# Reordering the entries of all five engines' instruction lists in a fused patch-embedding, attention and feed-forward kernel

## The chip, the cores and the metric

The kernel runs on one core of a Trainium2 chip. The metric is the device time of one execution in microseconds (us). TensorE is called PE here, VectorE DVE, ScalarE ACT, GpSimd POOL and SyncE SP, as the profile names them; PEld is PE's weight load.

## The reference

32 images of 3x224x224 and 32 texts of 128x192 go in. What is computed, with D = 192:

```python
loc  = dwconv(gelu(conv(x, pl_w, stride=16)))         # local branch, layer L
g    = gelu(conv(wavelet_packet(x), pg_w1))           # global branch
g    = gelu(dwconv(g)); glob = conv(g, pg_w2)         # layers G and W2
h    = (1 - gate) * loc + gate * glob                 # "mix"
h    = relu(dwconv(h)); h = relu(dwconv(h))           # layers F1 and F2
h    = dwconv(loc + h)                                # layer F3
t    = layernorm(tokens of h) * ln_g + ln_b; t = concat(cls, t, txt)      # 325 tokens an image
t    = t + attention(layernorm(t))                    # three MLPs, masked scores, layer norm of the result
t    = t + ffn(layernorm(t))                          # two products with rounded inputs and ternary weights
```

`dwconv` is a depthwise 3x3 convolution followed by a 192x192 product. The feed-forward part scales each token by its RMS norm and the weights `g_in`, rounds it to whole steps of its own scale, multiplies (192 to 1024), gates, scales by `g_out`, rounds again and multiplies (512 to 192).

## The kernel before, in words

The images are worked through in 16 pairs. A pair goes through a pipeline seven turns deep: in turn `it`, pair `it-1` is embedded, `it-2` runs layers G, L and F1's sums, `it-3` layers F1 to F3, `it-4` the MLPs of the attention, `it-5` and `it-6` scores, mixed values and the feed-forward part. Each engine has its own list: a function `turn` that is called for every turn, with a `fill` before and a `drain` behind. The entries of the lists are small functions (one to twelve instructions), written in an order by hand, and each engine executes its list strictly in that order. Between engines there are only semaphores: an entry begins with the waits for what it reads and for the buffers that it overwrites. So the lists' order alone decides when something runs; there is no scheduler.

The entries that the change and the prediction speak of:

- `taps` (DVE, L2264 and L2274): one of nine multiply-adds of a depthwise layer, 128x406, running sum in PSUM (`bank`), the ninth into `accA`. Nine of a layer depend on each other in a row.
- `products` (ACT, L1301) and `sum_products` (POOL, L3565 to L3583): the same nine taps for the remaining 64 channels, nine products on ACT, five additions on POOL (0 to 4: three of 128x392, two of 128x196), the last into `accB`. Layers F1 to F3 share the buffer `prod`, G and L share `early`: ACT's first product of F1 waits for POOL's addition 4 of F3.
- `token_scale_0` (DVE, L2393): mean and variance of the tokens; `token_root` (POOL, L3652 and L3542): from the variance an inverse root, one small multiply-add and one power, 128x6.
- `token_gain` (DVE, L2405): the product with the token weights, `w_g = (h2 - mean) * g_in`, five instructions of 128x192 a turn; `h2`, `g_in` and `w_g` all lie in SBUF. It is written in two entries, tiles 0 to 2 and tiles 3 to 4. `token_scale_1` (L2414) takes the largest value of each token from it, `token_scale_2` (L2427 to L2433) makes the scale `sm`, for which it needs `token_root`.
- `round_tokens` (ACT, L1347) rounds `w_g` with that scale, PE transposes it (`rounded_token_transposes`, L713), ACT copies it (`rounded_tokens`, L1367), PE multiplies (`ffn_in`, L724), ACT takes the tanh (`gate_tanh`, L1373), DVE gates (`gated` L2537, `lifted` L2557), POOL scales (`hidden_scale`, L3549) and takes a root (`hidden_root`, L3554 and L3542), DVE finds the scale (`hidden_round` 0 to 4), ACT rounds, PE transposes (`rounded_hidden_transposes`, L734) and multiplies (`ffn_out`, L744).
- `keys_out` (ACT, L1262) empties one of the two banks that PE's `mlp_half(.., 'kw2', ..)` (L617 and L618) and `values` (L645, L649) need next.
- `mix` (DVE, L2284 and L2286), `finished` (DVE, L2547, the output), `embed_chunk` (PE, L575).

The lines behind `token_gain` and `token_root`, in short:

```python
def token_gain(f, par, tiles):
    ...
    for n in tiles:
        done = v.scalar_tensor_tensor(w_g[0:m, n, :], joint(f, par, n), mv_f[0:m, n, 0:1],
                                      row("g_in", m), ALU.subtract, ALU.mult)
def token_root(f, par):
    pool.wait_ge(f1s, f * F1_STEPS + 2)      # token_scale_0 is done
    ...
    g.tensor_scalar(c1, mv_f[:, :, 1], 1.0 + RMS_EPS, RMS_EPS * LN_EPS, ALU.mult, ALU.add).then_inc(rs_f, 1)
    pool.wait_ge(rs_f, f + 1)
    root(c1).then_inc(rr_f, 1)
```

Of the kernel before, what the change touches and what calls it, by code (L numbers as in the profile page):

```python
# [145 lines left out]
def build(nc, xt, txt, cls, squares, f3w, v2w, plw, w1w, haar, cols, broads, gout, win, wout, mask,  # L146
          ident, out):
    ctx = ExitStack()
    with ctx:
# [396 lines left out]
        def _(pe):  # L546
# [293 lines left out]
            def turn(it, par, on):  # L840
# [4 lines left out]
                if on[5]:  # L845
                    values(it - 5, False)
                if on[7]:
                    rounded_hidden_transposes(*last_tile(it - 7))
# [4 lines left out]
                if on[2]:  # L853
                    if first(it - 2):
                        weight_totals()
                if on[6]:
                    if it - 6 in LEFT:
                        ffn_in(it - 6, 5)
# [18 lines left out]
                if on[2]:  # L877
                    if first(it - 2):
                        query_key_weights()
# [12 lines left out]
                if on[6]:  # L892
                    if it - 6 in LEFT:
                        rounded_token_transposes(it - 6, 5)
                    ffn_out(it - 6, 1)
                    if it - 6 in LEFT:
                        rounded_hidden_transposes(it - 6, 4)
# [10 lines left out]
                if on[6]:  # L908
                    if it - 6 in LEFT:
                        ffn_out(it - 6, 4)  # L910
                if on[4]:
                    transposes(it - 4, 0)
                    transposes(it - 4, 1)
                if on[6]:
                    rounded_hidden_transposes(it - 6, 2)
                if on[1]:
                    embed_chunk(it - 1, EMB_BB, range(4, 6))
                if on[6]:
                    ffn_out(it - 6, 2)
                if on[4]:  # L920
                    transposes(it - 4, 2)
                if on[3]:
                    layer_F2(it - 3)
                if on[4]:
                    mlp_wide(it - 4, 'qw1', U_Q1, xT)
                if on[6]:
                    rounded_token_transposes(it - 6, 4)
                if on[1]:
# [9 lines left out]
                if on[4]:  # L938
                    mlp_half(it - 4, 'kw1', U_K1, xT)
                if on[2]:  # L940
# [3 lines left out]
                if on[6]:  # L944
                    rounded_hidden_transposes(it - 6, 3)
                if on[1]:
                    embed_chunk(it - 1, EMB_GA, range(4, 6))
                if on[4]:
                    mlp_half(it - 4, 'vw1', U_V1, xT)
                if on[6]:  # L950
# [10 lines left out]
            def fill():  # L961
# [16 lines left out]
                embed_chunk(1, EMB_GA, range(0, 2))  # L978
                embed_chunk(1, EMB_GA, range(2, 4))
                query_key_weights()  # L980
                embed_chunk(1, EMB_GA, range(4, 6))

            def drain():
# [10 lines left out]
                rounded_hidden_transposes(11, 0)  # L994
                layer_F1(14)
                embed_chunk(15, EMB_LA, range(4, 6))
                mixed_values(12, 0)
                mixed_values(12, 1)
                first_busy(2)
                ffn_out(11, 0)  # L1000
                keep_busy(2)
                mixed_values(12, 2)
                keep_busy(1)
                rounded_token_transposes(11, 2)
                layer_G(15)
                keep_busy(1)
                transposes(13, 0)
                keep_busy(1)
                transposes(13, 1)
# [9 lines left out]
                keep_busy(1)  # L1019
                keep_busy(1)  # L1020
                rounded_token_transposes(11, 3)
                ffn_in(11, 3)
                mlp_wide(13, 'kw1', U_K1, xT)
                rounded_hidden_transposes(11, 2)
# [7 lines left out]
                layer_F3(14)  # L1032
                rounded_hidden_transposes(11, 3)
                mlp_wide(13, 'kw2', U_K2, hk)
                ffn_out(11, 3)
                mlp_half(13, 'kw2', U_K2, hk)
                rounded_token_transposes(11, 5)
                values(13, False)
# [5 lines left out]
                ffn_out(11, 4)  # L1044
                rounded_token_transposes(12, 0)
                mixed_values(13, 0)
                ffn_in(12, 0)
                mixed_values(13, 1)
                keep_busy(1)
                mixed_values(13, 2)  # L1050
# [3074 lines left out]
```

## Time and profile before

| | |
|---|---|
| time, median of 3 runs | 1116.88 us (1113.99 to 1118.11) |
| the profiled execution | 1116.41 us, span 1114.6 us, so 1.8 us lie around the span |
| PE busy | 1031.4 us, 93% |
| DVE busy | 1002.5 us, 90% |
| ACT busy | 876.7 us, 79% |
| POOL busy | 787.0 us, 71% |
| DMA | 41.14 MB, mean 37 GB/s |

The span has three parts: the fill, to about 190 us; turns that repeat each other, to about 870 us; the drain. Busy time is the time in which an engine has an instruction in flight. DVE's instructions overlap a little (the next one starts some 0.1 us before the one before it has ended), so what an instruction costs DVE is the distance to the next start.

### The profile page before, as it was taken

The numbers are of one execution on the slowest core, as the hardware profiler recorded it, in microseconds if no ns is written. First come the engines' busy times: TensorE is split into PE (matmuls) and PEld (weight loads), VectorE is DVE, ScalarE is ACT, GpSimd is POOL, SyncE is SP. The second block draws the span as 40 slices with busy tenths as digits, with TensorE's granted clock in tenths as the row PEclk, the third lists the DMA queues.
The fourth block names the chain that finished last, engine by engine and source line by source line (L and its number), as shares of the span: only waits on it lengthen the run. The fifth ranks groups of instructions, "written<-read, shape, count | busy, mean of one in ns | idle before, by whom it ended". The sixth has DMA issues, their size and how long they took to land.

```text
span 1114.6 us, 19153 instructions
## 1 busy us (share of the span) xinstructions
PE 1031.4 (93%) x5694; PEld 708.2 (64%) x5694; DVE 1002.5 (90%) x2859; ACT 876.7 (79%) x2167; POOL 787.0 (71%) x919
## 2 busy tenths in 40 slices
PE   5897999999999999999999999999999999888965
PEld 4675576766667585767667585767666676555622
DVE  0879778999999999999999999999999999888796
ACT  3646767897979798888979797988979787957545
POOL 4346577878777787877787787878787868674444
PEclk9989999999999999999999999999999999998988
DMA  9111010101010010101010010101010000000000
GB/s 351 51 44 44 1 52 10 48 13 56 5 48 25 21 51 21 52 17 55 7 62 5 24 48 21 52 17 55 13 56 5 24 9 17 12 17 17 16 13 23
DMA packets 23686, 41.14 MB, mean 37 GB/s; under 512 B 3648, under 2 KB 20384, under 8 KB 21280
## 3 DMA queue, kind: packets, MB, share of 16 engines
q1 hardware_dynamic: 23584, 39.93, 10.6%
q8 instruction: 46, 0.75, 0.3%
q14 instruction: 56, 0.46, 0.1%
HBM read 31.02 MB, written 7.99 MB: 35 GB/s over the span
## 4 chain that ended last, share of the span: by engine, by line
PE 48%; DVE 30%; ACT 12%; issue 6%; POOL 2%; DMA 0%; SPq 0%; DVEq 0%; POOLq 0%; ACTq 0%
PE bank L575 11%; DVE bank L2274 8%; PE bank L724 4%; DVE w_g L2405 3%; PE bank L553 3%; PE bank L554 2%; PE bank L666 2%; PE bank L607 2%; DVE y_f L2557 2%; PE bank L662 2%; ACT prod L1301 2%; ACT th L1373 1%; PE bank L618 1%; ACT xh L1315 1%; PE bank L744 1%
## 5 line engine op out<-in xcount | busy, mean ns | idle before, releaser
L2274 DVE SCALAR_TENSOR_TENSOR bank<-padA,c_col,bank 128x406 f32<-128x406 f32 x560 | 358.1, 639 | 9.0
L575 PE MATMUL bank<-x_sb,w_emb 128*128 128x392 f32 x576 | 219.3, 509 | 6.3 <-ACT padA L1249 4.0
L1301 ACT ACTIVATE prod<-padB,c_col 128x196 f32<-128x196 f32 x432 | 178.5, 449 | 7.2 <-POOL accB L3583 3.2
L575 PEld LDWEIGHTS bank<-x_sb,w_emb 128*128 128x128 f32 x576 | 100.8, 192 | 62.9 <-issue 11.8
L1301 ACT ACTIVATE early<-padB,c_col 128x196 f32<-128x196 f32 x288 | 119.9, 450 | 3.5 <-POOL accB L3583 3.5
L3549 POOL TENSOR_TENSOR yg<-y_f,c_gout 128x512 f32<-128x512 f32 (+2 forms) x73 | 92.9, 1272 | 30.7 <-DVE y_f L2557 21.5
L3565 POOL TENSOR_TENSOR prod<-prod 128x392 f32<-128x392 f32 x48 | 48.9, 1018 | 45.1 <-ACT prod L1301 43.8
L724 PE MATMUL bank<-w_in,xq 128*128 128x512 bf16 (+2 forms) x292 | 76.7, 386 | 3.6 <-ACT xq L1367 3.5
L3565 POOL TENSOR_TENSOR early<-early 128x392 f32<-128x392 f32 x32 | 32.6, 1019 | 57.5 <-ACT early L1301 57.5
L553 PE MATMUL bank<-accA,w_sq 128*128 128x196 f32 x256 | 66.5, 341 | 6.8 <-issue 3.6
L1373 ACT ACTIVATE th<-bank,sm 128x512 f32<-128x512 f32 (+2 forms) x73 | 50.0, 684 | 26.6 <-PE bank L724 25.2
L2264 DVE TENSOR_SCALAR bank<-padA,c_col 128x406 f32<-128x406 f32 x80 | 51.0, 638 | 18.3 <-ACT padA L1249 15.6
L607 PE MATMUL bank<-xT,w_sq 128*128 128x325 f32 x192 | 62.2, 444 | 2.7 <-ACT xT L1268 2.4
L554 PE MATMUL bank<-accB,w_sq 128*128 128x196 f32 x256 | 64.1, 332 | 0.0
L1315 ACT ACTIVATE xh<-h_sb,nm_a,rs_a 128x192 f32<-128x192 f32 (+1 forms) x144 | 59.9, 485 | 0.9 <-POOL nm_a L3590 0.9
L1353 ACT ACTIVATE r<-yg,s 128x512 f32<-128x512 f32 (+2 forms) x73 | 52.2, 715 | 10.5 <-DVE s L2236 10.3
L1378 ACT ACTIVATE sq_f<-y_f,sm 128x512 f32<-128x512 f32 (+2 forms) x73 | 52.5, 719 | 5.8 <-DVE y_f L2557 5.7
L3618 POOL TENSOR_TENSOR y_sb<-y_sb,c_row 128x1152 f32<-128x1152 f32 x14 | 36.9, 2634 | 27.8 <-ACT y_sb L1324 27.8
L1361 ACT ACTIVATE yq<-bank 128x512 bf16<-128x512 f16 (+2 forms) x73 | 42.9, 588 | 15.2 <-PE bank L734 14.9
L2537 DVE SCALAR_TENSOR_TENSOR ya<-th,bank 128x512 f32<-128x512 f32 (+2 forms) x73 | 49.9, 684 | 5.5 <-ACT th L1373 4.8
L3568 POOL TENSOR_TENSOR prod<-prod 128x392 f32<-128x392 f32 x48 | 50.0, 1042 | 6.1 <-ACT prod L1301 6.0
L553 PEld LDWEIGHTS bank<-accA,w_sq 128*128 128x128 f32 x256 | 44.8, 192 | 14.0 <-issue 7.8
(320 smaller groups left out, 3021.9 us busy)
## 6 DMA issues: line engine op xcount, KB each, us to landing
x_sb<-xt SPq DMA_DIRECT2D x16, 1176.0 KB, 5.2
out<-o_sb SPq DMA_DIRECT2D x64, 96.0 KB, 1.6
w_sq<-squares SPq DMA_DIRECT2D x1, 3840.0 KB, 15.8
h_sb<-txt SPq DMA_DIRECT2D x32, 51.8 KB
out<-o_sb SPq DMA_DIRECT2D x32, 48.0 KB, 2.0
h_sb<-txt SPq DMA_DIRECT2D x32, 44.2 KB
w_in<-win SPq DMA_DIRECT2D x1, 1024.0 KB, 17.9
h<-h SPq DMA_DIRECT2D x16, 48.0 KB, 1.9
```

What stands on the lines that cost most here:

```text
L553: mm(dstA[img], w[:, AA, :], chunks[img], start=True, stop=False)
L554: done = mm(dstA[img], w[:, B0A + img, :], chunks[2], start=False, stop=True)
L575: done = mm(pE[:, 0:2 * N_PATCH], w_emb[:, k, m, :], x_sb[:, k, :], start=k == 0, stop=k == KC - 1)
L607: mm(dst[c], w[:, AA, :], src[:, c, :], start=True, stop=False)
L724: done = mm(dst[0:m, :], xqs[s][:, c, 0:m], w_in[:, c, half * HID:(half + 1) * HID], start=c == 0, stop=c == 1)
L1301: made = go(grid(prod[ACC[s] ^ 1][:, k, :]), tap_view(padB[min(s, 2)], SIDE, k), ACT.Copy, scale=tapcol(s, 1, k))
L1315: done = go(xh[0:m, t, at:at + hi - lo], h_sb[0:m, n, lo:hi], ACT.Identity, bias=nm_a[0:m, n:n + 1], scale=rs_a[0:m, n:n + 1])
L1373: go(ths[s][0:m, :], gts[s][0:m, :], ACT.Tanh, scale=sm[par][0:m, 2, n:n + 1]).then_inc(f_th, 1)
L1378: go(sqs[s][0:m, :], yfs[s][0:m, :], ACT.Square, scale=sm[par][0:m, 3, n:n + 1], accum_out=s2s[s][0:m, 0:1]).then_inc(f_ss, 1)
L2274: v.scalar_tensor_tensor(grid(acc if k == TAPS - 1 else run), tap_view(pad, ROWS_A, k), tapcol(s, 0, k), grid(run), ALU.mult, ALU.add).the ...
L3549: g.tensor_tensor(ygs[s][0:m, :], yfs[s][0:m, :], c_gout[0:m, :], ALU.mult).then_inc(f_yg, 1)
L3565: g.tensor_tensor(pr[:, 0:2, :], pr[:, 0:2, :], pr[:, 2:4, :], ALU.add).then_inc(added, 1)
```

## The change

No instruction is added or taken away, apart from where a few of PE's filler matmuls (`keep_busy`) stand in the drain; there are as many as before. The entries of `turn`, `fill` and `drain` of PE, ACT, DVE and POOL stand in another order. The diff has some 3,000 lines; these are the places that the prediction speaks of, in `turn` of DVE, POOL and ACT:

```diff
 # DVE
                         hidden_bn(it - 5, odd, (4, 2))
                         token_scale_0(it - 5)
                         token_gain(it - 5, odd, range(0, 3))
+                        token_gain(it - 5, odd, range(3, NF))
                 if on[2]:
                     mix(it - 2)
...
-                    taps(it - 2, F1_, 0)
-                if on[5]:
-                    if not late(it - 5):
-                        token_gain(it - 5, odd, range(3, NF))
...
 # POOL
                     sum_products(it - 3, F3_, 2)
-                    sum_products(it - 3, F3_, 3)
-                if on[6]:
-                    hidden_root(it - 6, 4)
-                if on[3]:
-                    sum_products(it - 3, F3_, 4)
-                if on[5]:
+                if on[5]:
+                    if late(it - 5):
+                        late_token_root(it - 5, odd, 1)
                     if not late(it - 5):
                         token_root(it - 5, odd)
+                if on[3]:
+                    sum_products(it - 3, F3_, 3)
+                    sum_products(it - 3, F3_, 4)
+                if on[6]:
+                    hidden_scale(it - 6, 4)
+                    hidden_root(it - 6, 4)
...
 # ACT
+                    products(it - 2, F1_, range(3, 4))
+                    products(it - 2, F1_, range(5, 6))
+                    products(it - 2, F1_, range(4, 5))
+                if on[4]:
+                    keys_out(it - 4, 0)
```

The first place is DVE's list of a turn in the middle, from the variance of the tokens to their scale (`w_g` is the product with the token weights, `padA` of L2284 the mix, `bank<-w_g` the largest value, `o_sb` an output, `sm` the scale). Before:

```order
L2393 BN_AGGR mv_f<-st_f 128x2 x5
L2405 SCALAR_TENSOR_TENSOR w_g<-h_0,mv_f,c_row 128x192 x3
L2284 SCALAR_TENSOR_TENSOR padA<-bank,c_gate,mixA 128x14x14 x2
L2286 SCALAR_TENSOR_TENSOR padB<-bank,c_gate,mixB 128x14x14
L2264 TENSOR_SCALAR bank<-padA,c_col 128x406
L2405 SCALAR_TENSOR_TENSOR w_g<-h_0,mv_f,c_row 128x192 x2
L2223 TENSOR_REDUCE s<-yg 128x1
L2274 SCALAR_TENSOR_TENSOR bank<-padA,c_col,bank 128x406
L2414 TENSOR_REDUCE bank<-w_g 128x5
L2226 TENSOR_SCALAR s<-s,sm 128x1
```

In the changed list the same place reads (its line numbers are 5 higher):

```order
L2398 BN_AGGR mv_f<-st_f 128x2 x5
L2410 SCALAR_TENSOR_TENSOR w_g<-h_0,mv_f,c_row 128x192 x5
L2289 SCALAR_TENSOR_TENSOR padA<-bank,c_gate,mixA 128x14x14 x2
L2291 SCALAR_TENSOR_TENSOR padB<-bank,c_gate,mixB 128x14x14
L2419 TENSOR_REDUCE bank<-w_g 128x5
L2552 SCALAR_TENSOR_TENSOR o_sb<-bank,dq_2,h_1 128x192
L2432 TENSOR_TENSOR bank<-bank,sm 128x6
```

The five products stand in a row, and the largest value and the scale follow at once; the first taps of F1 and the steps of `hidden_round`, which stood between them, come behind.

The second place is POOL's list of the same turn, from `biased_tokens` (`hb_sb`) to the end of F3's additions (`prod`; `accB` is the last of them; `sm<-mv_f` and the power behind it are `token_root`; `yg` is `hidden_scale`; what an instruction waits for stands in brackets). Before:

```order
L3639 TENSOR_TENSOR hb_sb<-h_sb,c_row 128x1152 [waits txt_loaded,h2_ready,cls_put,tok_h]
L3549 TENSOR_TENSOR yg<-y_f,c_gout 128x512 [waits r2_ready,f_y]
L3565 TENSOR_TENSOR prod<-prod 128x392 [waits h_mul]
L3568 TENSOR_TENSOR prod<-prod 128x392 [waits h_mul]
L3571 TENSOR_TENSOR prod<-prod 128x392 [waits h_sum]
L3574 TENSOR_TENSOR prod<-prod 128x196 [waits h_sum]
L3554 TENSOR_SCALAR s<-s 128x1 [waits f_ss]
L3542 TENSOR_TENSOR s<-s,c_mhalf 128x1 [waits f_e]
L3583 TENSOR_TENSOR accB<-prod 128x196 [waits h_sum]
L3652 TENSOR_SCALAR sm<-mv_f 128x6 [waits f1s]
L3542 TENSOR_TENSOR sm<-sm,c_mhalf 128x6 [waits rs_f]
```

Now:

```order
L3644 TENSOR_TENSOR hb_sb<-h_sb,c_row 128x1152 [waits txt_loaded,h2_ready,cls_put,tok_h]
L3570 TENSOR_TENSOR prod<-prod 128x392 [waits h_mul]
L3573 TENSOR_TENSOR prod<-prod 128x392 [waits h_mul]
L3576 TENSOR_TENSOR prod<-prod 128x392 [waits h_sum]
L3657 TENSOR_SCALAR sm<-mv_f 128x6 [waits f1s]
L3547 TENSOR_TENSOR sm<-sm,c_mhalf 128x6 [waits rs_f]
L3579 TENSOR_TENSOR prod<-prod 128x196 [waits h_sum]
L3588 TENSOR_TENSOR accB<-prod 128x196 [waits h_sum]
L3554 TENSOR_TENSOR yg<-y_f,c_gout 128x512 [waits r2_ready,f_y]
L3559 TENSOR_SCALAR s<-s 128x1 [waits f_ss]
```

`token_root`, which waits for the variance, stands three instructions further ahead, and F3's last two additions and `hidden_scale` of tile 4 stand behind it.

The third place is ACT's list from the last of the value MLP's outputs (`hv`) to the first rounded tokens (`r<-w_g`); `padA` is the output of an embedding, `k` is `keys_out`, and `prod` and `early` are `products`. Before:

```order
L1257 ACTIVATE hv<-bank,c_col 128x325 x3
L1301 ACTIVATE prod<-padB,c_col 128x196 x2
L1249 ACTIVATE padA<-bank,c_col 128x14x14 x2
L1262 ACTIVATE k<-bank,c_qk 128x325
L1301 ACTIVATE prod<-padB,c_col 128x196 x3
L1262 ACTIVATE k<-bank,c_qk 128x325
L1301 ACTIVATE early<-padB,c_col 128x196 x2
L1301 ACTIVATE prod<-padB,c_col 128x196
L1347 ACTIVATE r<-w_g,sm 128x192
```

Now:

```order
L1257 ACTIVATE hv<-bank,c_col 128x325
L1301 ACTIVATE prod<-padB,c_col 128x196
L1249 ACTIVATE padA<-bank,c_col 128x14x14 x2
L1301 ACTIVATE prod<-padB,c_col 128x196
L1301 ACTIVATE early<-padB,c_col 128x196
L1301 ACTIVATE prod<-padB,c_col 128x196 x5
L1262 ACTIVATE k<-bank,c_qk 128x325
L1347 ACTIVATE r<-w_g,sm 128x192
L1262 ACTIVATE k<-bank,c_qk 128x325 x2
```

The first `keys_out` had two products between it and the last `hv`, and now has eight.

## Rows read from the trace of the kernel before

**Rows 1.** Busy times by stretch, one turn: length, PE, PEld, DVE, ACT, POOL, PE's clock, DMA.
```profile
620.60:682.50 61.90, 60.25 (x345) 41.91 (x345) 60.04 (x171) 53.75 (x136) 48.86 (x55) 1.00 0.10 33
```
**Rows 2.** Waits of PE, then DVE, 248.6 to 868.7 us: total us, times, longest.
```profile
PE bank L713 <- ACT r L1347: 9.1, 10, 1.2
PE bank L734 <- DVE y_f L2557: 5.3, 10, 0.5
PE bank L607 <- ACT xT L1268: 2.1, 9, 0.2
...
DVE ya L2537 <- ACT th L1373: 2.5, 9, 0.3
DVE r_key L2590 <- PE bank L670: 2.0, 10, 0.2
```
**Rows 3.** Groups by line, DVE, 248.6 to 868.7 us: xcount, busy us, mean ns.
```profile
L2405 DVE SCALAR_TENSOR_TENSOR w_g<-h,mv_f,c_row 128x192 f32<-128x192 f32 x50 | 35.6, 759 | 0.4
```
**Rows 4.** The same group: duration min, median, max in ns.
```profile
L2405 DVE SCALAR_TENSOR_TENSOR w_g<-h,mv_f,c_row x50: 404/616/1178, 248.6 to 811.1; 128x192 f32<-128x192 f32 x50
```
**Rows 5.** Timeline of DVE in one turn: start, us, instruction, xcount.
```profile
620.57 2.60 DVE L2405 SCALAR_TENSOR_TENSOR w_g<-h,mv_f,c_row 128x192 f32<-128x192 f32 x3
623.09 0.74 DVE L2284 SCALAR_TENSOR_TENSOR padA<-bank,c_gate,mixA 128x196 f32<-128x196 f32 x2
...
624.75 0.94 DVE L2405 SCALAR_TENSOR_TENSOR w_g<-h,mv_f,c_row 128x192 f32<-128x192 f32 x2
625.61 0.67 DVE L2223 TENSOR_REDUCE s<-yg 128x1 f32<-128x512 f32 x1
...
630.45 0.22 DVE L2433 SCALAR_TENSOR_TENSOR sm<-sm,c_ws,bank 128x6 f32<-128x6 f32 x1
...
634.88 0.68 DVE L2537 SCALAR_TENSOR_TENSOR ya<-th,bank 128x512 f32<-128x512 f32 x1
```
**Rows 6.** Timeline of POOL beside it.
```profile
620.70 1.16 POOL L3568 TENSOR_TENSOR prod<-prod 128x392 f32<-128x392 f32 x1 [0.38 <-ACT prod L1301]
...
624.55 0.60 POOL L3583 TENSOR_TENSOR accB<-prod 128x196 f32<-128x196 f32 x1
625.23 0.20 POOL L3652 TENSOR_SCALAR sm<-mv_f 128x6 f32<-128x6 f32 x1
625.52 1.38 POOL L3542 TENSOR_TENSOR sm<-sm,c_mhalf 128x6 f32<-128x6 f32 x1
```
**Rows 7.** Timelines of DVE and POOL in the drain, second pair from the end.
```profile
982.09 1.94 DVE L2405 SCALAR_TENSOR_TENSOR w_g<-h,mv_f,c_row 128x192 f32<-128x192 f32 x5
...
981.90 0.60 POOL L3583 TENSOR_TENSOR accB<-prod 128x196 f32<-128x196 f32 x1
...
982.87 1.38 POOL L3542 TENSOR_TENSOR sm<-sm,c_mhalf 128x6 f32<-128x6 f32 x1
```
**Rows 8.** Timeline of DVE: taps, alone and in a row.
```profile
603.80 2.68 DVE L2274 SCALAR_TENSOR_TENSOR bank<-padA,c_col,bank 128x406 f32<-128x406 f32 x4
```
**Rows 9.** Timelines of PE and ACT where `keys_out` and the next turn's start lie.
```profile
628.82 0.77 PE L617 MATMUL bank<-hk,w_sq 128*64 128x325 f32 x4
...
632.71 1.03 PE L724 MATMUL bank<-w_in,xq 128*128 128x512 bf16 x4
...
625.24 0.81 ACT L1301 ACTIVATE prod<-padB,c_col 128x196 f32<-128x196 f32 x2 [0.33 <-POOL accB L3583]
...
626.58 0.53 ACT L1262 ACTIVATE k<-bank,c_qk 128x325 f32<-128x325 f32 x1
```
**Rows 10.** Timelines of ACT and DVE, tanh and gate at a turn's start.
```profile
571.84 0.69 ACT L1373 ACTIVATE th<-bank,sm 128x512 f32<-128x512 f32 x1 [1.58 <-PE bank L724]
...
572.94 0.68 DVE L2537 SCALAR_TENSOR_TENSOR ya<-th,bank 128x512 f32<-128x512 f32 x1
```
**Rows 11.** Timeline of DVE at the drain's start.
```profile
868.74 3.18 DVE L2405 SCALAR_TENSOR_TENSOR w_g<-h,mv_f,c_row 128x192 f32<-128x192 f32 x5
...
872.17 0.74 DVE L2284 SCALAR_TENSOR_TENSOR padA<-bank,c_gate,mixA 128x196 f32<-128x196 f32 x2
```

More of the change, by code:

```diff
@@ L915, in turn @@
                     rounded_hidden_transposes(it - 6, 2)
[L916 to L919, printed above, removed]
+                    if it - 6 in LEFT:
+                        ffn_out(it - 6, 4)
                 if on[4]:
@@ new lines, in turn @@
+                if on[3]:
+                    products(it - 3, F3_, range(4, 5))
+                if on[6]:
+                    gate_tanh(it - 6, 4, par)
+                if on[1]:
+                    products(it - 1, G_, range(0, 1))
+                if on[3]:
+                    products(it - 3, F3_, range(5, 6))
+                    products(it - 3, F3_, range(1, 2))
+                if on[1]:
+                    products(it - 1, G_, range(2, 3))
+                if on[4]:
+                    mlp_out(it - 4, U_K1, hk, 'kb1', ACT.Gelu, 0)
@@ new lines, in turn @@
+                if on[4]:
+                    mlp_out(it - 4, U_K1, hk, 'kb1', ACT.Gelu, 2)
+                if on[3]:
+                    products(it - 3, F3_, range(8, 9))
+                if on[6]:
+                    round_hidden(it - 6, 3)
+                if on[1]:
+                    products(it - 1, G_, range(6, 7))
+                if on[2]:
+                    loc_out(it - 2)
+                if on[1]:
+                    products(it - 1, G_, range(3, 4))
+                    products(it - 1, G_, range(5, 6))
@@ L1601, in turn @@
                         rounded_hidden(it - 6, 4)
-                if on[1]:
-                    products(it - 1, G_, range(8, 9))
+                if on[5]:
+                    round_tokens(it - 5, odd, 0)
                 if on[4]:
+                    keys_out(it - 4, 1)
                     keys_out(it - 4, 2)
@@ L2736, in turn @@
                 if on[6]:
+                    finished(it - 6, 3)
+                if on[5]:
+                    if not late(it - 5):
+                        token_scale_2(it - 5, odd)
+                if on[2]:
+                    taps(it - 2, F1_, 0)
+                if on[6]:
+                    hidden_round(0, it - 6, 4, par)
                     hidden_round(1, it - 6, 4, par)
+                if on[2]:
+                    taps(it - 2, F1_, 1)
+                if on[6]:
+                    hidden_round(2, it - 6, 4, par)
                 if on[2]:
@@ L2857, in turn @@
                 if on[2]:
+                    taps(it - 2, F2_, 1)
+                if on[5]:
+                    if late(it - 5):
+                        late_scale_0(it - 5, odd, 1)
+                        late_output(it - 5, odd, 2)
+                if on[2]:
                     taps(it - 2, F2_, 2)
@@ L2897, in turn @@
                 if on[5]:
+                    if late(it - 5):
+                        late_scale_1(it - 5, odd, 1)
+                    hidden_round(3, it - 5, 2, odd)
+                if on[2]:
+                    if first(it - 2):
+                        query_key_blocks()
+                if on[5]:
+                    if late(it - 5):
+                        late_gain(it - 5, odd, 1)
+                    hidden_round(4, it - 5, 2, odd)
+                if on[4]:
+                    if not late(it - 4):
+                        output_bn(it - 4, 2)
+                if on[2]:
+                    taps(it - 2, F2_, 7)
+                if on[5]:
                     gated(it - 5, 3)
@@ L3058, in fill @@
                 taps(3, G_, 7)
+                taps(3, G_, 8)
                 key_offsets(0)
```

1568 lines of the change are left out of this document (752 added, 816 removed).

## The prediction, made before the changed kernel had run

> **What bounds the kernel now.** I read first the busy times by stretch. From 248.6 to 868.7 us ten turns repeat each other, 62.0 us each. In one of them PE is busy for 60.25 of 61.9 us and DVE for 60.04, ACT for 53.75 and POOL for 48.86, PE's granted clock being 1.00 throughout, the 2.4 GHz level [rows 1]. So two engines are nearly full, and the question is which one holds the other.
>
> The waits answer it. In these ten turns PE waits 9.1 + 5.3 + 2.1 = 16.5 us for others, 1.65 a turn, and the two larger waits end with what comes from DVE: rounded tokens, which ACT can make only when DVE has the scale, and `y_f`, which DVE writes. DVE waits only 2.5 + 2.0 = 4.5 us [rows 2]. The rest of DVE's 62 us is its own list. DVE holds PE.
>
> Then I looked for what in DVE's list takes longer than it must. The token products are 50 instructions of one shape, 404 to 1178 ns, 616 in the median [rows 4], 759 on average [rows 3]. The timeline shows why. Three of them take 2.60 us from 620.57 [rows 5], and beside them POOL has additions of 128x392, one of which lasts 1.16 us, and F3's last addition runs to 625.15, into the second pair's first [rows 6]. Each engine stands while the other's instruction runs: they take turns. Both operands of the product lie in SBUF. DVE's taps, whose second operand is in PSUM, keep their 0.64 us all the time. The median of 616 belongs to the first of the second pair (624.75), which waits out POOL's `accB` (to 625.15) and then goes on.
>
> **The price of the collision.** The three and the two take 623.09 - 620.57 = 2.52 and 625.61 - 624.75 = 0.86 us to the next start, 3.38 together [rows 5]. Alone one takes 0.404 us [rows 4] and the next starts 0.08 before its end (the three end at 623.17, the mix starts at 623.09 [rows 5]), so five take 1.63. What can be saved is 1.75 us a turn. The mean says the same: 50 x (0.759 - 0.404) = 17.8 us in ten turns [rows 3, 4].
>
> **Do they lie apart afterwards?** In the new lists POOL comes to `token_root` after three of F3's additions and waits there for DVE's `token_scale_0`, and the five products follow `token_scale_0` on DVE at once. While they run, POOL does a multiply-add of 0.20 and a power of 1.38 us on 128x6 [rows 6], and only then the next addition. By start that is 1.67 us from the one to the power's end, against 1.63 for the products. What such a power does to the products stands in the drain: five of them took 1.94 us, of which the first waited 0.41 for `accB` to end (982.50), and the power ran beside the last four from 982.87 [rows 7]. 1.94 - 0.41 leaves 1.53 for what five need alone. The power costs them nothing.
>
> The Trainium skill's page "SBUF — State Buffer", section "Who interferes with whom", speaks against this place: a DVE instruction with two SBUF inputs contends with a GpSimd instruction that reads SBUF, and whichever is first holds the shared ports for the whole instruction. The power reads SBUF, so by it one product would wait 1.38 us, and the saving would be 0.37 a turn. The drain's rows do not show it for an operation of six columns, so I go by the rows.
>
> **DVE's list.** Apart from the 1.75, the new order has 12 places in a turn instead of 15 where a tap stands right behind the tap that it depends on. Four taps in a row take 2.68 us, 0.67 each [rows 8]; with another instruction between, the start to start is 0.55. That is 3 x 0.12 = 0.36 us. The list falls from 62.0 - 0.45 of waits = 61.5 to about 59.4. All other moves on DVE I cost at nothing: the same instructions, covered by this slack.
>
> **PE's list is next.** PE has 62.0 - 1.65 = 60.3 us of its own a turn, and its order hardly changes. DVE now has 0.9 us to spare against it. So the end is set by PE, and the gain is what is left of PE's 1.65 us of waits, not the 1.75 of the collision:
> - Tokens, 0.91 a turn. From the first product to the scale `sm` it is 630.67 - 620.57 = 10.1 us now [rows 5]. In the new list 1.63 for products, 1.1 for the mix, 1.1 for the largest value, 0.3 for an output and 1.2 for the scale stand there, 5.3. The rounded tokens can be 4.8 us earlier; this wait goes.
> - `y_f`, 0.53 a turn. DVE started its gate at 572.94, the tanh had ended at 572.53 [rows 10]. 0.41 of it was DVE's lateness; 0.12 is the path through PE, ACT and DVE and stays.
> - `xT`, 0.21 a turn. A matmul group of 0.33 us (`ffn_out` of tile 2) now stands before the one that waits. It goes.
> - New: ACT's first `keys_out`. It has six more products before it, 0.35 each (two take 0.81 with their overlap [rows 9]), 2.1 us. It ended at 627.11, and PE's `mlp_half` needs it at 628.82 [rows 9]; the first product of F1 waited 0.33 for POOL's `accB`, which is now 1.4 us earlier. 627.11 + 2.1 - 0.4 = 628.8. That is a tie; I put 0.2 a turn on it. The bounds are nothing, and 2.1 if none of it is covered.
>
> So 0.3 of 1.65 stays, and ten turns give 16.5 - 3 = 13.5 us.
>
> **Fill and drain.** The fill has no token products before 188 us, and a few taps change places: nothing, within 1 us either way. The drain begins with six products in 872.17 - 868.74 = 3.43 us [rows 11], 1.96 alone; its `token_root` is moved ahead in the same way. I take 1.5 for this pair. The rest of the drain is latency from one tile to the next: nothing, within 2.
>
> The sum is 13.5 + 1.5 = 15 us from the profiled execution's 1116.4 (span 1114.6 and 1.8 around it), which is 0.5 below the median of the runs: 1101.5 us, a turn of 60.6.
>
> **The rivals.**
> - ACT takes over. `keys_out` behind the eight products is late by about 0.9 us instead of 0.2, since ACT's list has more moves than I followed. PE keeps 1 us a turn of waits: gain 6.5 + 1.5 = 8, 1108.5, between 1105 and 1112. For it speaks that the handoff is a tie; against it that ACT idles 8 us a turn. 0.20.
> - The change doesn't do what it says. POOL comes to `token_root` late, with F3's additions still under the products. From the rows, F3's second addition ends at 621.86 after a wait of 0.38 for ACT [rows 6], and the third takes 1.1; without the `yg` of 1.4 us ahead of them, which now stands behind, POOL would be ready at 621.55, 1.0 us after the products' present start. So the first product may well still find the third addition running and wait up to 1.0 us for it, once. That takes DVE's spare 0.9, and a DVE that is later meets less of the addition, so up to there it costs nothing. Only if POOL is later by one more addition does it add about 1.1 to every turn: then DVE's list is back at 61.5 and the time at 1112 to 1117. 0.11.
> - By the rule of the ports the products wait for the power. A saving of 0.37 + 0.36 of DVE's list a turn, 7.3 in ten, nothing in the drain: 1109. The Trainium skill's page is named above. 0.03, since ten turns and the drain contain such pairs at 404 ns [rows 4].
> - Slower. A loop is made tight: `token_scale_0`, POOL's `token_root` (1.67), F3's last two additions (1.3), ACT's first product of F1, an embedding's output, seven products and `keys_out` (4.0), PE's `mlp_half` (1.5), transposes and an embedding chunk (1.5), `ffn_in` (1.0), tanh (0.7), and DVE's gate: with handoffs 12.1 us. DVE itself takes 634.88 - 620.57 = 14.31 now [rows 5] and 12.6 after. Spare 0.5. With PE's 1.65 and DVE's 0.9, a lateness over 3 us a turn makes it slower than now, and 3.6 makes it 6 us slower in ten turns: 1123. For it: POOL now waits for DVE with F3's additions behind it. Against: no single entry was moved by as much. 0.08.
>
> **How the numbers follow.** The forecast has 0.58. The range reaches from all of PE's waits and the drain's other collisions gone (16.5 + 3.5 us, 1096) to the far end of ACT taking over, 1112; the 0.11 and 0.08 lie outside. A measurement here tells about 0.5%, 5.6 us. Faster by more: 0.58, 0.16 of the first rival's 0.20, and the rule's 0.03, so 0.77; within it 0.15; slower 0.08.
>
> **What would show it.** Of the five token products four at 404 to 420 ns, at most the first longer; a turn of 60.3 to 60.9 us; PE's wait for rounded tokens gone; its wait for `y_f` near 0.1; DVE with waits of about 1 us a turn. Products at 700 or a PE wait at L617 for `keys_out` near 1 us would prove it wrong.

## The result, and the profile after

The changed kernel takes 1092.88 us (median of 4 runs, 1090.22 to 1093.53) against 1117.49 for the kernel before (median of 4): 0.978 of it, interval 0.976 to 0.979. That is 24.6 us less where 15 were forecast, and the time lies below the forecast range of 1096 to 1112. The profiled execution took 1093.53, with a span of 1091.7, which is 22.9 below the profiled execution of the kernel before.

The first token product of each turn cuts these two spans into comparable parts:

| part | before, us | after, us | difference |
|---|---|---|---|
| to the first turn's first product | 248.6 | 249.9 | +1.3 |
| ten turns | 620.1 | 601.4 | -18.7 |
| drain | 245.9 | 240.4 | -5.5 |

One steady turn, the median of the ten, takes 60.05 us, from 61.94. The busy times of that stretch, columns as in [rows 1]:

```profile
610.20:670.20 60.00, 59.65 (x342) 41.96 (x343) 58.11 (x171) 53.53 (x135) 48.87 (x55) 1.00 0.11 34
```

DVE's busy time fell by 1.9 us, near the 1.75 of the collision's price; PE's by 0.6, which nothing in the forecast said. PE's clock is 1.00 in both, the 2.4 GHz level. The waits of PE and then of DVE over the ten turns, against [rows 2]:

```profile
PE bank L734 <- DVE y_f L2562: 1.9, 10, 0.2
PE bank L607 <- ACT xT L1268: 0.3, 1, 0.3
...
DVE r_key L2595 <- PE bank L670: 2.2, 10, 0.2
DVE o_sb L2552 <- PE bank L744: 2.2, 9, 0.2
DVE st_f L2384 <- DMA h<-h: 0.4, 1, 0.4
```

PE's waits are 2.2 us instead of 16.5; the wait for the rounded tokens is gone, and none for `keys_out` came. The token products (min/median/max in ns, whole span, against [rows 3, 4]):

```profile
L2410 DVE SCALAR_TENSOR_TENSOR w_g<-h,mv_f,c_row x70: 404/412/445, 191.0 to 964.7; 128x192 f32<-128x192 f32 x70
```

Not one of the 70 is over 445 ns; the median was 616, the longest 1178. (The last two pairs, in the drain, use another line; one place is left there, where two products take 1.68 us.) The timeline of DVE in one turn, against [rows 5], and of POOL beside it, against [rows 6]:

```profile
610.18 1.74 DVE L2410 SCALAR_TENSOR_TENSOR w_g<-h,mv_f,c_row 128x192 f32<-128x192 f32 x5
611.83 0.75 DVE L2289 SCALAR_TENSOR_TENSOR padA<-bank,c_gate,mixA 128x196 f32<-128x196 f32 x2
...
614.22 0.42 DVE L2552 SCALAR_TENSOR_TENSOR o_sb<-bank,dq,h 128x192 f32<-128x192 f32 x1 [0.24 <-PE bank L744]
...
615.52 0.22 DVE L2438 SCALAR_TENSOR_TENSOR sm<-sm,c_ws,bank 128x6 f32<-128x6 f32 x1
```

```profile
609.14 1.02 POOL L3576 TENSOR_TENSOR prod<-prod 128x392 f32<-128x392 f32 x1
610.24 0.41 POOL L3657 TENSOR_SCALAR sm<-mv_f 128x6 f32<-128x6 f32 x1
610.74 1.39 POOL L3547 TENSOR_TENSOR sm<-sm,c_mhalf 128x6 f32<-128x6 f32 x1
612.10 0.60 POOL L3579 TENSOR_TENSOR prod<-prod 128x196 f32<-128x196 f32 x1
```

F3's third addition ends at 610.16, just before the first product starts at 610.18, and the fourth begins at 612.10, after the mix has begun. The five products lie beside `token_root` alone. The margin is small: in nine of the ten turns the addition ends between 0.05 us before the product's start and 0.003 after it. (On POOL's list `token_root` passed four instructions, F3's last two additions and the two of a `hidden_root`, not three as the section on the change says.) From the first product to the scale `sm` it is 5.56 us, from 10.1. So the steps of the mechanism are all there. Whether they make the 18.7 us of the ten turns is what the runs below ask.

### The profile page after: what moved, and what is told of

It is laid out like the page before. It is cut to its first block, busy times and chain, and to the rows that moved or that the text cites. A ratio compares the mean times of both kernels' runs of the same rounds, so it can differ in the third digit from the quotient of the medians.

```text
span 1091.7 us, 19103 instructions
## 1 busy us (share of the span) xinstructions
PE 1023.6 (94%) x5644; PEld 707.4 (65%) x5694; DVE 980.1 (90%) x2859; ACT 871.5 (80%) x2167; POOL 786.5 (72%) x919
## 4 chain that ended last, share of the span: by engine, by line
PE 72%; DVE 18%; ACT 5%; issue 3%; POOL 1%; DMA 0%; SPq 0%; DVEq 0%; ACTq 0%; POOLq 0%
PE bank L575 15%; PE bank L607 5%; PE bank L724 5%; PE bank L553 5%; PE bank L554 4%; DVE bank L2279 4%; PE bank L609 3%; PE bank L618 3%; PE bank L617 3%; PE bank L666 2%; PE bank L557 2%; PE bank L558 2%; PE bank L556 2%; PE bank L734 2%; PE bank L744 2%
## 5 line engine op out<-in xcount | busy, mean ns | idle before, releaser
L1301 ACT ACTIVATE early<-padB,c_col 128x196 f32<-128x196 f32 x288 | 123.0, 449 | 15.4 <-POOL accB L3588 15.3
L3554 POOL TENSOR_TENSOR yg<-y_f,c_gout 128x512 f32<-128x512 f32 (+2 forms) x73 | 92.8, 1271 | 25.3 <-DVE y_f L2562 22.9
L724 PE MATMUL bank<-w_in,xq 128*128 128x512 bf16 (+2 forms) x253 | 68.3, 387 | 6.1 <-ACT xq L1367 4.2
L3570 POOL TENSOR_TENSOR prod<-prod 128x392 f32<-128x392 f32 x48 | 48.9, 1019 | 25.8 <-ACT prod L1301 25.8
L1353 ACT ACTIVATE r<-yg,s 128x512 f32<-128x512 f32 (+2 forms) x73 | 52.3, 717 | 16.5 <-DVE s L2241 16.5
L724 PEld LDWEIGHTS bank<-w_in,xq 128*128 128x128 bf16 (+2 forms) x292 | 27.8, 99 | 40.8 <-issue 10.0
```

Of the source, the lines that this page charges most:

```text
L724: done = mm(dst[0:m, :], xqs[s][:, c, 0:m], w_in[:, c, half * HID:(half + 1) * HID], start=c == 0, stop=c == 1)
L1301: made = go(grid(prod[ACC[s] ^ 1][:, k, :]), tap_view(padB[min(s, 2)], SIDE, k), ACT.Copy, scale=tapcol(s, 1, k))
L1353: go(r2s[s][0:m, :], ygs[s][0:m, :], ACT.Copy, scale=s2s[s][0:m, 6:7], bias=MAGIC_H).then_inc(r2_ready, 1)
L3554: g.tensor_tensor(ygs[s][0:m, :], yfs[s][0:m, :], c_gout[0:m, :], ALU.mult).then_inc(f_yg, 1)
L3570: g.tensor_tensor(pr[:, 0:2, :], pr[:, 0:2, :], pr[:, 2:4, :], ALU.add).then_inc(added, 1)
```

## The experiments

A turn is the distance between the first products of two turns. Times are medians; each ratio is to the kernel before on the same chip, with its interval.

### The collision alone, taken away in the old lists

```
GpSimd turn               VectorE turn
  F3 addition 1             token_scale_0
+ token_root                token_gain 0..2
  F3 additions 2, 3, 4    + token_gain 3..4
  hidden_root               mix, F1 tap 0
  F3 addition 5           - token_gain 3..4
- token_root
```

> The kernel before with the collision alone taken away, in the turn of the two lists: GpSimd's token_root now stands between F3's first and second addition, and VectorE's second group of token products joins the first, so that all five lie beside token_root; TensorE's and ScalarE's lists, fill and drain are those of before. Theory A (the collision is what the ten turns lost): all five products of a turn take 404 to 420 ns, the turn falls from 61.97 us to between 60.1 and 60.7, and the time by 12 to 19 us, to 1098 to 1105. Theory B (the gain of the turns came from the new order of TensorE's and ScalarE's lists, and the collision is only beside it): products as in A, but the turn stays above 61.4 and the time falls by less than 6 us. A third reading: F3's last additions come about 1 us later and something waits for them; then a wait for F3's product sum shows on ScalarE or TensorE, and the time lies between the two.

Measured: 1118.3 us, 1.000 (0.999 to 1.001), turn 62.00. The products took 414 ns on average, 419 at most, and nothing came of it: that is what theory B said, together with the wait for F3's sum (`accB`) of the third reading. The waits of PE, then of DVE:

```profile
PE bank L713 <- ACT r L1347: 8.7, 10, 0.9
PE bank L790 <- POOL accB L3581: 4.2, 10, 0.6
...
DVE ya L2537 <- ACT th L1373: 13.7, 19, 1.1
```

DVE has the freed time, and spends it waiting for the tanh (13.7 us in ten turns, 2.5 before). The chain that ended last, in order of time (start, us, engine, tile, line), shows whose it is:

```profile
561.93 0.46 DVE mv_f L2393 x4
562.46 0.43 POOL sm L3650
562.97 1.39 POOL sm L3540
564.36 0.99 POOL prod L3566
565.42 1.02 POOL prod L3569
...
568.07 0.58 POOL accB L3581
569.45 0.71 ACT padA L1249 x2
...
573.08 0.35 ACT r L1347
573.77 1.37 PE bank L575 x4
```

This is the loop of the forecast's slower rival: `token_scale_0`, `token_root`, F3's additions, which now come behind it, ScalarE's list, and only then the rounded tokens. In this kernel it happens to be as long as the chain that it replaces. So the run does not say that the collision is worth nothing; it says that this way of undoing it puts something of the same length in its place. Two theories were left. **A2** says that the collision counts as far as the next list lets it through. **C** says that in the old order ScalarE's list holds PE as well, so that no edit of DVE pays.

```
VectorE turn, kernel before, GpSimd's list untouched
  token_scale_0
- token_gain 0..2
  mix, F1 tap 0
- token_gain 3..4
  hidden_round(0), F1 tap 1
+ F1 taps 2, 3 (from behind)
+ token_gain 0..4
  token_scale_1, hidden_round(1)
```

> The kernel before with VectorE's turn alone edited: all token products stand behind the fourth tap of F1, so that they lie beside GpSimd's token_root; GpSimd's list and so F3's additions are those of before, and with them the wait for the product sum that the first experiment brought in (PE on accB, 0.4 us a turn) cannot come. Theory A2 (the collision holds the turn wherever it stands in VectorE's chain, and the first experiment only put F3's additions on the path in its place): four of five products at 404 to 420 ns, no wait for accB, the turn at 60.9 to 61.4, the time 5 to 11 us below before. Theory C (VectorE's chain is not alone: ScalarE's list, by the rounded tokens that TensorE waits 0.9 us a turn for, is as long as it in the old order, so that no edit of VectorE and GpSimd pays): turn 61.8 to 62.0, the wait for the rounded tokens stays at 0.9 us, VectorE waits for th instead, time within 3 us of before.

Measured: 1110.33 us, 0.994 (0.993 to 0.996), turn 61.48. Products 412 ns. The waits:

```profile
PE bank L734 <- DVE y_f L2557: 5.4, 10, 0.5
PE bank L713 <- ACT r L1347: 4.1, 10, 0.4
...
DVE padA L2284 <- ACT locB L1413: 8.0, 9, 0.9
```

Of the 1.7 us a turn that the products give back, 0.9 goes into a new wait: the mix, now earlier, waits for ScalarE's `loc_out`. The turn lies just above A2's bounds and below C's. Taking that wait away too:

```
ScalarE turn, on top of the edit above
- products(it - 1, G_, 5)
  products(it - 3, F3_, 4)
- products(it - 1, G_, 0)
  products(it - 3, F3_, 8)
  loc_out(it - 2)
+ products(it - 1, G_, 5), products(it - 1, G_, 0)
```

> The kernel with late products (VectorE's turn edited alone) and one edit of ScalarE's turn beside it: loc_out and the last product of F3 stand ahead of two products of G, 0.7 us earlier, since VectorE's mix waited 0.9 us a turn for loc_out's second half there. Theory A2 (what the collision costs comes through as far as the next list lets it): the wait for locB falls to 0.2 us and the turn from 61.48 to between 60.8 and 61.1, 10 to 12 us below before. Theory C (in the old order another chain of ScalarE takes over at once: th, or the rounded tokens): the wait is gone, another one of about its size shows on VectorE or TensorE, and the turn stays above 61.3.

Measured: 1104.84 us, 0.990 (0.988 to 0.991), turn 60.79. The wait for the rounded tokens is gone altogether:

```profile
PE bank L734 <- DVE y_f L2556: 4.3, 10, 0.4
PE bank L607 <- ACT xT L1268: 2.2, 9, 0.2
...
DVE padA L2283 <- ACT locB L1413: 1.7, 8, 0.2
```

And the control, ScalarE's edit with the products where they were:

> The kernel before with only the edit of ScalarE's turn that the run before added (loc_out and F3's last product 0.7 us earlier); VectorE's products stay where they were and collide as before. Theory A2 (the 1.16 us a turn that both edits gave come from the products run apart, and ScalarE's edit only lets them through): products at 759 ns on average as before, turn 61.7 to 61.95, time within 3 us of before. Rival (ScalarE's edit gives them, since it takes the wait for the rounded tokens away): turn 60.8 to 61.3, 7 to 12 us below before.

Measured: 1114.71 us, 0.998 (0.997 to 0.999), turn 61.86, products 734 ns. The group of the products, and PE's waits:

```profile
L2404 DVE SCALAR_TENSOR_TENSOR w_g<-h,mv_f,c_row 128x192 f32<-128x192 f32 x50 | 34.3, 734 | 0.4
```
```profile
PE bank L713 <- ACT r L1347: 7.9, 10, 0.8
PE bank L734 <- DVE y_f L2556: 5.4, 10, 0.5
```

Both runs came out as A2 said. ScalarE's edit gives 0.08 us a turn with the collision in place, and with the products apart the turn is another 1.07 shorter, for 5 x (0.734 - 0.413) = 1.6 us of product time. These two kernels differ in VectorE's list, which also has the mix and the taps of F1 ahead of the products. What that order is worth by itself, with the collision kept, was not run; the next experiment leaves VectorE's list as it is.

### The collision put back into the new lists

```
GpSimd turn, changed kernel
  F3 additions 1, 2, 3
- token_root
  F3 additions 4, 5
+ token_root
```

> The changed kernel with GpSimd's token_root put back behind F3's fourth and fifth addition, and nothing else: these two additions (0.6 us each) now stand beside the first token products. Theory A: one or two products of each turn take 0.6 to 1.2 us, VectorE's chain behind them ends about 0.8 us later, TensorE's wait for y_f grows by as much, and the turn rises from 60.05 to between 60.6 and 61.0: +6 to +10 us in all. Theory B: VectorE has room by now (58.1 us busy in a turn of 60.0), TensorE's list is the bound, and the time moves by less than 2 us.

Measured: 1097.39 us, 0.982 (0.979 to 0.985), turn 60.40. The products' group and PE's first wait:

```profile
L2410 DVE SCALAR_TENSOR_TENSOR w_g<-h,mv_f,c_row 128x192 f32<-128x192 f32 x50 | 24.4, 550 | 0.4
```
```profile
PE bank L734 <- DVE y_f L2562: 5.8, 10, 0.6
```

Products longer by 5 x 0.137 = 0.69 us a turn make the turn 0.35 longer, and PE's wait for `y_f` grows by about as much (0.19 to 0.58). `token_root` itself comes later here too, but in the turn from 552.74 us it ends 1.4 us before DVE needs it, so it isn't what holds `y_f`. The mechanism is there in the new lists too, at half its price: smaller than A said, larger than B. In product time the run restores less than half of the old collision.

### Which lists, and which part of the program

Each of these kernels is a hybrid: the kernel before with some functions taken whole from the changed one.

> The kernel before with the changed kernel's turn on all engines; fill and drain of before. The ten turns went down by 18.7 us, the drain by 5.5, the fill rose by 1.3. Theory A (each part is worth what its own list gives): about 18 to 19 us below before, near 1098.5, 60.05 us a turn. Rival (the drain's gain comes from the state in which the new turns leave the engines): about 24 us below, near 1093.5.

> The kernel before with the changed kernel's drain on all engines; fill and turn of before. Theory A (the drain has its own gain): about 5.5 us below before, near 1111.5, with the turns at 61.97. Rival (the drain gains only by what the new turns hand over): within 1.5 us of before.

> The kernel before with the changed kernel's turn on VectorE and GpSimd; TensorE's, ScalarE's and SyncE's turns, fill and drain of before. Theory A2: most of the gain of the turns, 61.95 to 60.5 or less, 13 to 18 us below before. Theory C: the products run at 404 to 420 ns, and yet the turn stays above 61.5 and the time falls by less than 5 us, since ScalarE's list still holds TensorE at the rounded tokens.

> The kernel before with the changed kernel's turn on TensorE and ScalarE; VectorE, GpSimd and SyncE, fill and drain of before, so that the collision of 1.75 us a turn stays. Theory A2: VectorE's chain still holds TensorE, y_f waits of 0.5 us a turn and more, turn 61.4 or more, gain under 6 us. Theory C: the wait for the rounded tokens is gone, the turn falls to between 60.8 and 61.4, the gain is 5 to 11 us, with the collision in place. Both pairs of lists are needed if this one and the one before it gain little each, and the 16 to 18 us of all lists together.

> The kernel before with the changed kernel's turn on all engines but TensorE, fill and drain of before. By theory C the lists of VectorE, GpSimd and ScalarE belong together and TensorE's few moved steps carry little: the turn is at 60.2 to 60.5, of which 0.16 us a turn is the matmul of L558 that TensorE's old order puts ahead of a transpose that waits. If TensorE's order is needed as well (its transposes(it - 4) now have an EMB_BB chunk between them, and ffn_out(it - 6, 2) stands behind layer_F2), the turn is above 60.8, with a wait on TensorE that the changed kernel does not have.

> The kernel before with the changed kernel's turn on all engines but ScalarE, fill and drain of before. Theory C (the 2.6 us a turn that VectorE's and GpSimd's new lists alone lost are ScalarE's: it makes six products of G ahead of F3's last ones, GpSimd waits 4.7 us for these and VectorE's mix 2.5 us for loc_out): the turn is at 64 to 65, as there, the time 20 to 30 us above before. Rival (TensorE's old order lost them): 61 or less.

> The kernel before with the changed kernel's turn on all engines but VectorE, fill and drain of before. Its second group of products stands behind mix and the first tap of F1, as before, so that it meets F3's last additions or hidden_scale. If VectorE's list is no more than the collision and the taps in a row, the turn is at 60.6 to 61.3 (up to 0.6 us of products and 0.4 us of taps above 60.05); if its places are tied to those of ScalarE as GpSimd's are, above 61.5, with a wait of VectorE for ScalarE or of TensorE for y_f of 0.5 us a turn or more.

| taken from the changed kernel | us | ratio | turn | products, ns |
|---|---|---|---|---|
| turn of all engines | 1100.81 | 0.986 (0.983 to 0.989) | 60.05 | 412 |
| drain of all engines | 1113.71 | 0.996 (0.995 to 0.998) | 61.95 | 761 |
| turn of VectorE, GpSimd | 1144.1 | 1.024 (1.023 to 1.026) | 64.59 | 414 |
| turn of TensorE, ScalarE | 1123.03 | 1.006 (1.004 to 1.007) | 62.28 | 810 |
| turn of all but TensorE | 1109.98 | 0.994 (0.993 to 0.996) | 60.93 | 438 |
| turn of all but ScalarE | 1154.53 | 1.035 (1.033 to 1.038) | 65.39 | 413 |
| turn of all but VectorE | 1120.15 | 1.003 (1.001 to 1.004) | 61.60 | 685 |

The lists belong together. VectorE's and GpSimd's new lists, which are the ones that part products and additions, are 27 us slower alone, with the products at 409 to 419 ns; neither theory had that. All but ScalarE's is 38 us slower, further out than theory C said. The waits of DVE and POOL in that run show where the time goes:

```profile
DVE padA L2284 <- ACT locB L1413: 26.1, 10, 2.6
...
POOL prod L3565 <- ACT prod L1301: 50.3, 10, 5.1
```

GpSimd waits 5.1 us a turn for ScalarE's products of F3: in ScalarE's old list six products of G stand among them, in the new one four, and the two for which GpSimd's first two additions wait come earlier in the list. That ScalarE's list makes the difference is shown, since the kernel with the turns of all engines differs from this one in that list alone; which of its moves does was not tried apart. TensorE's few moves carry 0.9 us a turn, more than theory C gave them: without them DVE waits for `ffn_out` and PE for `y_f`.

```profile
PE bank L734 <- DVE y_f L2562: 9.4, 21, 0.7
...
DVE o_sb L2552 <- PE bank L744: 7.7, 10, 0.8
```

TensorE's and ScalarE's new lists alone are slower too: the collision stays, and PE waits 0.5 us a turn for `keys_out` and 0.5 for `y_f`. That goes against theory C, which had 5 to 11 us of gain here.

With all new lists but VectorE's the products collide again (685 ns) and the turn is at 61.60, with waits of 0.5 us a turn of PE for `y_f` and 0.7 of DVE for the tanh. So VectorE's list is tied to the others, the second reading of that run's expectation. Its time can't be read against its turn: the profile is of the fastest of its ten executions, 3.8 us below their median.

Turn and drain, by contrast, can be told apart: 16.7 and 3.8 us, each about 2 us less than theory A said of it, together 20.5 of the 24.6. With both, some 4 us more come; 2.5 of them lie in the last turn, which takes 63.4 us with the old drain behind the new turns and 60.95 in the changed kernel.

### Is there more?

```
VectorE turn, changed kernel       GpSimd drain, second run only
  token_scale_1                    + late_output_root(14, 1)
- finished(it - 6, 3)              + late_token_root(14, 0, 0)
  token_scale_2                      hidden_scale(13, 2)
+ finished(it - 6, 3)              - late_output_root(14, 1), late_token_root(14, 0, 0)
```

> The changed kernel with one step of VectorE's turn moved: finished(it - 6, 3), which waits 0.24 us a turn for TensorE's ffn_out, behind token_scale_2. If what is left of TensorE's wait for y_f (0.19 us a turn) comes from there, that wait goes and the turn falls from 60.05 to 59.8 to 59.9, 1.5 to 2.5 us in all. If TensorE's list is the bound, the wait goes and the turn stays at 60.0 or more.

> The changed kernel with two small steps moved: finished(it - 6, 3) behind token_scale_2 in VectorE's turn, as in a run before, and, in the drain, two roots of pair 14 ahead of hidden_scale(13, 2) in GpSimd's list, where GpSimd stands idle for 2.1 us. If the roots hold pair 14's scales (the reduction before them ends 0.7 us earlier than the root), 0.5 to 1 us in the drain and 0 to 1 us in the turns: 0.5 to 2 us below the changed kernel. If VectorE's product, which still lies beside hidden_scale, ends last anyway, no difference from it.

> The changed kernel itself, beside the kernel before on the same chip, as the measure for the run before this one: 0.977 to 0.979 of before, near 1093.

Measured: 1092.76 us (0.979, 0.977 to 0.981) with the first edit, 1092.72 (0.979, 0.977 to 0.981) with both, 1093.13 (0.979, 0.977 to 0.981) for the changed kernel beside them. No difference can be told. DVE's wait of 0.24 us for `ffn_out` is gone with both edits, the turn is 60.02, and PE still waits 0.17 us a turn for `y_f` (0.19 without the edits). With DVE's list at 60.05 - 0.44 of waits = 59.6 us and PE's at 59.9, taking away DVE's wait left the wait on PE nearly where it was, as the first run's second reading says (TensorE's list is the bound).

## Why the forecast was right in kind and wrong in size

**The collision and its parting: right.** Products at 404 to 445 ns, POOL on time at `token_root`, the power beside them free, DVE's list at 59.6 (forecast 59.4), the wait for the rounded tokens gone, `y_f` at 0.19 (forecast 0.12), a turn of 60.05 (forecast 60.3 to 60.9, so below it). Two details were off without harm: `token_root` takes 1.89 us by start where 1.67 were counted, since its multiply-add is held up (0.39 us for 0.20), and a turn has 13 taps right behind the one they depend on, not 12. That POOL came in time was in part luck: the forecast could not tell whether the third addition would still run, and it ended 0.02 us before the first product. DVE's waits are 0.5 us a turn where about 1 was forecast: PE left it less time to spare, see below. How much of the 1.89 us a turn the collision carries is bounded, not settled: 0.35 for the 0.69 us of product time that can be put back into the new lists, and 1.07 for 1.6 in the old ones, where VectorE's order differs as well. The rest lies in the lists together; that they don't add up one by one is shown by the hybrids, which steps it is was not tried apart.

**"All other moves on DVE I cost at nothing", and PE's "order hardly changes": wrong as a reason.** I took the parting as the cause and the rest as cover. Parting gave 0 or 6.5 us by itself, by what stood behind it, and 11.9 with one move of ScalarE's; the changed lists without ScalarE's cost 38, and without PE's few moves a turn is 0.9 us longer. The rest of the order is what lets the parting through.

**"PE has 60.3 us of its own a turn": the step that failed in the turns.** Taken by the same division, turn less waits, the list is 62.01 - 1.65 = 60.36 before and 60.14 - 0.22 = 59.92 after. PE has the same instructions, so 0.44 us a turn, 4.4 in ten, is time that the forecast took for PE's own and that the new lists save. Three quarters of it are waits that the view of waits shows too short. PE's timeline before and after, at the rounded tokens' transposes:

```profile
629.52 0.81 PE L618 MATMUL bank<-hk,w_sq 128*128 128x325 f32 x2
631.21 0.29 PE L713 MATMUL bank<-c_id,r 128*128 128x128 f16 x2 [0.88 <-ACT r L1347]
```
```profile
619.02 0.81 PE L618 MATMUL bank<-hk,w_sq 128*128 128x325 f32 x2
619.68 0.28 PE L713 MATMUL bank<-c_id,r 128*128 128x128 f16 x2
```

After, the transposes start 0.66 us behind the two matmuls' start, before their modelled end at 0.81. Before, the same two are counted busy to 630.33 and the wait from there, 0.88; but PE could have gone on at 630.18. So the wait was 1.03. The other wait that goes, for `xT`, before and after, is shown too short in the same way:

```profile
605.52 0.49 PE L558 MATMUL bank<-accB,w_sq 128*128 128x196 f32 x2
606.25 1.33 PE L607 MATMUL bank<-xT,w_sq 128*128 128x325 f32 x4 [0.24 <-ACT xT L1268]
```
```profile
595.15 0.49 PE L558 MATMUL bank<-accB,w_sq 128*128 128x196 f32 x2
595.48 0.49 PE L744 MATMUL bank<-w_out,yq 128*128 128x192 bf16 x4
```

After, the next matmul starts 0.33 us behind the two of L558, which are counted busy for 0.49. Before, the wait is counted from 606.01, but PE could have gone on at 605.85: 0.40 instead of 0.24. Worked out from all starts over nine turns, the matmuls of L558 take 1.64 us a turn before and 1.47 after, L618's at this place 0.81 and 0.65. That makes 0.33 of the 0.44. So the forecast's terms for tokens and for `xT`, 0.91 and 0.21 a turn, were each too small by 0.16. The hidden part of the `xT` wait is gone with TensorE's new list beside ScalarE's old one, and with ScalarE's new list beside TensorE's old one (L558 at its shorter time in both); either new list is enough, while the expectation of the run without TensorE's new list had put it down to TensorE's old order alone.

By subtraction the ten turns' 18.7 us are 16.5 - 2.2 = 14.3 of waits that the view shows (forecast 13.5; the 0.2 a turn put on `keys_out` was not needed) and 4.4 that it doesn't, of which 3.3 were found in these two places. With the 4.4 added, the forecast would have been 1097, still inside its range, if barely; the lower end had all the waits that the view shows as the most that could be won. To fall below it took the drain as well.

**"The rest of the drain is latency from one tile to the next: nothing": the second step that failed.** The collisions there fell by 1.9 us (products' sum 11.9 to 10.0), 1.4 of them in the first pair, for which 1.5 was forecast. But the drain fell by 5.5 in the two profiles, and by 4.8 in that of the run that changes it alone. All eleven profiles with the old drain have it at 244.0 to 245.9 us, the five with the new one unedited at 239.0 to 241.1, so some 5 us are real. By stretches between first products it fell by 1.7, rose by 0.5, and fell by 1.6, 1.6 and 1.0.

The first 1.6, in the third stretch, goes with PE's granted clock and not with the new order. The stretch before, in the first experiment (the old drain too), and after (columns as in [rows 1]):

```profile
982.09:1020.85 38.76, 32.15 (x203) 22.67 (x201) 31.01 (x118) 24.48 (x55) 22.08 (x29) 0.91 0.06 19
984.72:1022.01 37.29, 30.69 (x203) 21.60 (x201) 31.00 (x119) 24.37 (x55) 22.06 (x29) 0.95 0.07 20
963.38:1000.51 37.13, 31.97 (x206) 22.28 (x208) 30.93 (x121) 24.13 (x55) 19.86 (x25) 0.95 0.07 20
```

With the clock at 0.95 the old drain takes 37.3 us there, as the new one does. At 0.91, PE had 6.8 us at the 1.2 GHz level instead of 3.4. Over the whole drain it had 25.9 us at that level before and 18.5 after; what the new order has to do with that was not tried.

PE's waits in the drain changed in both directions. The largest fall and the largest rise, before and after:

```profile
PE bank L713 <- DVE o_sb L2547: 10.5, 15, 2.7
...
PE bank L734 <- ACT w_emb L1353: 1.8, 3, 1.0
```
```profile
PE bank L713 <- DVE o_sb L2552: 5.8, 8, 1.3
PE bank L734 <- ACT w_emb L1353: 4.7, 4, 2.1
```

PE's transposes of rounded tokens wait 4.7 us less for DVE's `finished` to empty their bank, most of it in the last stretch, which as a whole is only 1.0 us shorter. So the failed step is known, a drain that was taken as latency which order can't change; which of its moves gives the 3 us or so beside the collisions stays open.

**The fill: right, within 1 us or so.** Its +1.3 us can't be told from chance: with the fill of before the first turn began at 246.4 us in one run and at 252.2 in another.

**The rivals.** ACT did not take over, and no wait for `keys_out` came, though with the new lists of TensorE and ScalarE alone PE waits 0.5 us a turn for it. The slower rival's loop is real: it is the chain of the first experiment. In the changed kernel it doesn't hold the turn; that this is because F3's products come earlier from ScalarE is a reading, which the run without ScalarE's new list bears out (GpSimd then waits 5.1 us a turn for them).

## What to carry to other kernels

An instruction that two engines make longer for each other is worth as much as the next list lets through: price it, then move what stands next behind it in a run of its own, since the same 1.7 us a turn gave 0, 6.5 and 11.9 us of the whole time here. The waits of the bounding engine are not the upper end of a gain: work out its list from start to start, since the matmuls here overlap the next ones by 0.16 us (0.49 and 0.33, 0.81 and 0.65), and that much of a wait behind them lies inside their busy time. An order planned for all engines can't be judged by the lists of two of them.

## What was not expected of the hardware

The collision has a small other side. `token_root`'s multiply-add, six columns, takes 0.39 us now that it starts some 0.06 us behind the first product, and took 0.20 before, where it started 0.48 us behind one that the additions had held up [rows 5, 6]; the groups of POOL after, and before:

```profile
L3657 POOL TENSOR_SCALAR sm<-mv_f 128x6 f32<-128x6 f32 x11 | 4.3, 394 | 1.4 <-DVE mv_f L2398 0.7
```
```profile
L3652 POOL TENSOR_SCALAR sm<-mv_f 128x6 f32<-128x6 f32 x10 | 2.0, 200 | 0.8
```

That is what the Trainium skill's page "SBUF — State Buffer", section "Who interferes with whom", says of an instruction that comes second: it waits for the first. The power behind it does not follow the rule: it took 1.39 us beside the other products, 1.38 where only the last 0.2 us of a product lay beside it [rows 5, 6], and the products beside it took 404 to 445 ns. The additions of 128x196 and more do follow it: behind one of 128x196 a product took 616 ns [rows 4 to 6]. What sets the power apart, its few columns or its kind, was not tried.
